# Reordering the first projections, the split of Wo and the last half block of a transformer layer

**Profile.** One profiled execution on the slowest core, in us unless ns is written; L12 is line 12 of the kernel. 1 busy time (PEld: TensorE's weight loads), 2 busy tenths in 40 slices (PEclk: granted clock), 3 DMA queues, 4 the chain that ended last, 5 costly groups with the idle time before them and its releaser, 6 DMA issues.

```text
span 1065.7 us, 19618 instructions
## 1 busy us (share of the span) xinstructions
PE 1014.2 (95%) x7006; PEld 934.0 (88%) x7006; DVE 754.8 (71%) x2119; ACT 663.3 (62%) x1415; POOL 395.2 (37%) x480
## 2 busy tenths in 40 slices
PE   7799999999999999999999899998999999999995
PEld 6689888888878898888888799997999999999884
DVE  6778766787776787667777654347645778788894
ACT  5877767777767776677777542333334566666683
POOL 2544454545364445444554400000370122322232
PEclk8999999999999999999999999999999999999998
DMA  9500000000000000000002106664573232232231
GB/s 285 141 2 16 2 15 16 11 6 16 15 2 16 15 17 1 16 16 1 17 11 80 36 31 225 228 228 155 195 251 82 42 60 41 42 59 41 35 46 20
DMA packets 51376, 67.44 MB, mean 63 GB/s; under 512 B 9168, under 2 KB 47056, under 8 KB 50128
## 3 DMA queue, kind: packets, MB, share of 16 engines
q1 hardware_dynamic: 44128, 56.74, 16.6%
q0 software_dynamic: 7152, 9.46, 5.6%
HBM read 42.79 MB, written 23.40 MB: 62 GB/s over the span
## 4 chain that ended last, share of the span: by engine, by line
PE 69%; issue 10%; DVE 10%; ACT 5%; POOL 5%; DVEq 0%; DMA 0%; POOLq 0%; ACTq 0%
PE scores L1440 6%; PE scores L1441 5%; PE scores L1442 5%; PE shared L1440 5%; PE shared L1442 5%; PE shared L1441 5%; PE flip L1523 5%; PE summed L1440 4%; PE summed L1441 4%; PE summed L1442 4%; PE mixed L1440 3%; PE mixed L1441 3%; PE mixed L1442 3%; PE flip L1440 3%; PE flip L1442 3%
## 5 line engine op out<-in xcount | busy, mean ns | idle before, releaser
L531 POOL TENSOR_TENSOR probs<-probs,rinv 128x256 f32<-128x256 f32 (+3 forms) x252 | 177.1, 734 | 175.9 <-DVE rinv L992 175.9
L968 DVE CUSTOM_DVE_ANT_0 probs<-scores,mask 128x256 f32<-128x256 f32 (+3 forms) x252 | 118.9, 489 | 74.6 <-issue 74.6
L659 ACT ACTIVATE probs<-probs,nbias,rq 128x256 f32<-128x256 f32 (+3 forms) x252 | 164.0, 652 | 0.0
L595 POOL DMA_INDIRECT out<-y,meta x39 | 66.4, 1704 | 191.8 <-DVE y L1279 187.0
L514 POOL TENSOR_TENSOR rq<-ssq,power 128x4 f32<-128x4 f32 x80 | 82.2, 1028 | 97.5 <-DVE ssq L977 97.5
L883 DVE TENSOR_TENSOR pT_lo<-flip,pT_hi 128x512 fp32r<-128x512 f32 x160 | 103.8, 681 | 20.3 <-ACT pT_hi L665 20.1
L883 DVE TENSOR_TENSOR ew_lo<-resident,ew_hi 128x1024 fp32r<-128x1024 f32 (+3 forms) x114 | 112.8, 991 | 1.0 <-ACT ew_hi L675 0.8
L665 ACT ACTIVATE pT_hi<-flip 128x512 fp32r<-128x512 f32 x160 | 88.8, 595 | 20.9 <-PE flip L1523 20.5
L675 ACT ACTIVATE ew_hi<-resident 128x1024 fp32r (+6 forms) x114 | 97.8, 873 | 4.9 <-PE shared L1442 2.5
L675 ACT ACTIVATE h_hi<-h 128x512 fp32r<-128x512 f32 (+1 forms) x96 | 53.7, 559 | 69.5 <-DVE h L1021 69.5
L1440 PE MATMUL scores<-kT_hi,qT_lo 128*128 128x128 f32 (+3 forms) x256 | 88.6, 346 | 8.1 <-DVE rowmax L968 5.1
(11 more groups left out here) (243 smaller groups left out, 3364.3 us busy)
## 6 DMA issues: line engine op xcount, KB each, us to landing
resident<-experts SPq DMA_DIRECT2D x9, 1920.0 KB, 8.5
slots_dram<-rows_out SPq DMA_DIRECT2D x2, 2120.0 KB, 18.7
xb<-x2n_dram SPq DMA_DIRECT2D x16, 256.0 KB, 7.1
out<-y SPq DMA_DIRECT2D x16, 256.0 KB, 2.2
xb<-slots_dram SPq DMA_DIRECT2D x16, 256.0 KB, 3.2
x_tok<-x SPq DMA_DIRECT2D x16, 128.0 KB, 2.5
probs<-Wq SPq DMA_DIRECT2D x8, 256.0 KB, 6.1
wo_raw<-Wo SPq DMA_DIRECT2D x4, 512.0 KB, 8.8
```

Of the source, the lines that this page charges most:

```text
L531: pool.tensor_tensor(row, row, scale, ALU.mult).then_inc(s_probs, 1)
L595: pool.indirect_dma_start(out=out, out_offset=bass.IndirectOffsetOnAxis(ap=meta[:, r, EXPERTS:META].bitcast(mybir.dt.int32), axis=0), in_= ...
L659: nc.scalar.activation(row, row, ACT.Exp, bias=nbias[:, u, h:h + 1], scale=rq[:, s % KV, h:h + 1], accum_out=rowsum[:, u, h:h + 1]).then_i ...
L968: nc.vector.tensor_tensor_reduce(out=probs_of(s, h), in0=scores[p % 2][:, 0:n_keys], in1=mask[:, SEQ - n_keys:SEQ], scale=1.0, scalar=-3.0 ...
```

**Timings so far.**

- median of three runs: 1066.79 us (1065.37 to 1068.11)
- the profiled execution, its own time: 1067.48 us
- span of the profiled execution: 1065.7 us
- busy: TensorE, VectorE, ScalarE, GpSimd: 95%, 71%, 62%, 37%
- mean granted clock of TensorE: 0.988

**Task.**

```python
def attention(x):                       # x = layernorm(input)
    q = rms_norm(heads(x @ Wq), gq)     # Wq: 256 x 2048
    k = rms_norm(heads(x @ Wk), gk)     # Wk: 256 x 512
    v = heads(x @ Wv)                   # Wv: 256 x 512
    p = softmax(causal(q @ k.T * D ** -0.5))
    return (p @ v) @ Wo                 # Wo: 2048 x 256

def ffn(x):                             # x = layernorm(after attention)
    s = sigmoid(x @ w_router.T)         # top 2 of 8, weights normalised
    y = sum(w_e * ((silu(x @ wg[e].T) * (x @ wu[e].T)) @ wd[e].T) for e in top2)
    return y + sum((silu(x @ sg[j].T) * (x @ su[j].T)) @ sd[j].T for j in range(2))

x = x + attention(layernorm(x))
x = x + ffn(layernorm(x))
```

**Change tried.**

- The fills of tile 0 come in another order: QT before KT, and V as the last of them instead of in step 2. The pieces of Wk, Wq and Wv are loaded in the order of that use, and the gains are loaded after the fourth piece.
- The low halves of the last four pieces of Wq (8 to 11) are made by GpSimd instead of VectorE.
- The 12, 6 and 16 transposes of stir become 4 and 2 matmuls; none stand behind the projections.
- The pieces of Wo are split in steps 3 to 6, one in each, instead of two each in steps 1 and 2. Their raw form lies in the parts of the K and V buffers that the third tile is the first to write, and TensorE waits for one piece at a time.
- VectorE sums the squares of K of tile 1 at the start of step 2.
- In the last half block VectorE makes the low half of the down weights before it scales the result of the block before, and TensorE runs three matmuls that nobody reads ahead of its down projection. In every half block TensorE transposes each part as soon as it is there, and begins the down products after the first part.

The diff, with little of its context:

```diff
--- before
+++ after
@@ -20,6 +20,7 @@
 LAG = 2
+WARM_END = 3
 NEG = -1.0e30
@@ -40,7 +41,7 @@
     if g == 2:
-        return ([] if t % QT else [("V", t, 0)]) + ([("Q", t + 1, 0)] if more else [])
+        return ([] if t % QT or t == 0 else [("V", t, 0)]) + ([("Q", t + 1, 0)] if more else [])
     return [("Q", t + 1, 1)] if more else []
@@ -50,7 +51,7 @@
-FIRST_FILLS = [("XT", 0, 0), ("K", 0, 0), ("Q", 0, 0), ("Q", 0, 1), ("KT", 0, 0), ("QT", 0, 0)]
+FIRST_FILLS = [("XT", 0, 0), ("K", 0, 0), ("Q", 0, 0), ("Q", 0, 1), ("QT", 0, 0), ("KT", 0, 0), ("V", 0, 0)]
 FILLS = FIRST_FILLS + [f for s in range(ALL_STEPS) for f in early(s) + middle(s) + late(s)]
@@ -70,11 +71,11 @@
 SBUF_AT = 16512
-PIECE_COLS = [0, 1024, 1536, 2048, 2560, 512]
+PIECE_COLS = [0, 1024, 1536, 512, 2048, 2560]
 PIECES, WO_PIECES = KT * len(PIECE_COLS), 4
 SPLIT_AT = {0: [10, 11]}
-WO_SPLIT_AT = {1: [0, 1], 2: [2, 3]}
-WARM = (12, 6, 16)
+WO_SPLIT_AT = {3: [0], 4: [1], 5: [2], 6: [3]}
+WARM = (4, 2)
 NORMS = [("x", 0), ("x", 1)] + [n for t in range(TILES) for n in (
@@ -178,7 +179,12 @@
         REST_AT = Q_AT + 8224 + 512
-        wo_raw = nc.alloc_sbuf_tensor_at("wo_raw", [P, HEADS * HID], F32, offset=REST_AT)
+        KT_AT = REST_AT + 4 * (2 * HEADS * P + 2 * HEADS * HID)
+        wo_k = [nc.alloc_sbuf_tensor_at(f"wo_k{i}", [P, KV, SEQ], F32, offset=KT_AT + 8192 * i) for i in range(2)]
+        wo_v = [nc.alloc_sbuf_tensor_at(f"wo_v{i}", [P, QT, KV * D], F32, offset=KT_AT + 8192 * (2 + i))
+                for i in range(2)]
+        wo_raw = [t[:, 2:4, :].rearrange("p t (a n) -> p (t a) n", n=HID) for t in wo_v]
+        wo_raw += [t[:, :, 2 * P:4 * P] for t in wo_k]
@@ -240,6 +246,7 @@
         s_w_hi, s_w_lo = sem("s_w_hi"), sem("s_w_lo")
+        s_w_lo_too = sem("s_w_lo_too")
         s_wo_raw = [sem(f"s_wo_raw{n}") for n in range(WO_PIECES)]
@@ -263,7 +270,7 @@
         def wo_columns(t, n):
-            return t[:, n * 4:n * 4 + 4, :].rearrange("p h n -> p (h n)")
+            return t[:, n * 4:n * 4 + 4, :]
@@ -381,17 +388,17 @@
             load_x(0)
-            sp.dma_start(gains[:, 0:1], gq).then_inc(s_gain, 16)
-            sp.dma_start(gains[:, 1:2], gk).then_inc(s_gain, 16)
             for n in range(PIECES):
                 load_piece(n)
-                if n == 5:
+                if n == 3:
+                    sp.dma_start(gains[:, 0:1], gq).then_inc(s_gain, 16)
+                    sp.dma_start(gains[:, 1:2], gk).then_inc(s_gain, 16)
+                if n == 7:
                     load_x(1)
             for n in range(WO_PIECES):
-                sp.dma_start(wo_raw[:, n * 1024:(n + 1) * 1024].rearrange("p (h n) -> p h n", h=4),
-                             wo[n * 4 * P:(n + 1) * 4 * P, :].rearrange("(h p) n -> p h n", p=P)
+                sp.dma_start(wo_raw[n], wo[n * 4 * P:(n + 1) * 4 * P, :].rearrange("(h p) n -> p h n", p=P)
                              ).then_inc(s_wo_raw[n], 16)
@@ -513,6 +520,12 @@
+            def split_low_too(n):
+
+                pool.wait_ge(s_w_hi, n + 1)
+                high_, lo_ = columns(n)
+                pool.tensor_tensor(lo_, raw[:, n, :], f32(high_), ALU.subtract).then_inc(s_w_lo_too, 1)
+
             def normalise_keys(t):
@@ -533,9 +546,13 @@
             normalise_keys(0)
+            split_low_too(8)
+            rms_scale(("Q", 0, 0))
+            split_low_too(9)
+            rms_scale(("Q", 0, 1))
             layernorm_scale(1)
-            rms_scale(("Q", 0, 0))
-            rms_scale(("Q", 0, 1))
+            split_low_too(10)
+            split_low_too(11)
             for s in range(ALL_STEPS):
@@ -611,8 +628,7 @@
                 act.wait_ge(s_wo_raw[n], 16)
-                nc.scalar.activation(wo_columns(wo_hi, n), wo_raw[:, n * 1024:(n + 1) * 1024], ACT.Copy
-                                     ).then_inc(s_wo_hi, 1)
+                nc.scalar.activation(wo_columns(wo_hi, n), wo_raw[n], ACT.Copy).then_inc(s_wo_hi, 1)
@@ -628,6 +644,8 @@
                     c = t % QT * P
+                    if t == 2:
+                        act.wait_ge(s_wo_lo, WO_PIECES)
                     nc.scalar.activation(kT_hi[:, :, c:c + P], src[:, :].rearrange("p (g k) -> p g k", g=KV),
@@ -667,8 +685,6 @@
                 act.wait_ge(s_mixed, s + 1)
-                if s == 0:
-                    act.wait_ge(s_wo_lo, WO_PIECES)
                 nc.scalar.activation(oT_hi[:, g * GW:(g + 1) * GW], mixed[:, :], ACT.Copy).then_inc(s_oT_hi, 1)
@@ -701,15 +717,20 @@
                 split_high(n)
-            for n, f in enumerate((("K", 0, 0), ("Q", 0, 0), ("Q", 0, 1))):
-                tokens(f)
-                square(f)
-                if n == 0:
-                    split_high(6)
-                split_high(7 + n)
+            tokens(("K", 0, 0))
+            square(("K", 0, 0))
+            split_high(6)
+            tokens(("Q", 0, 0))
+            split_high(7)
+            high(("QT", 0, 0))
+            tokens(("Q", 0, 1))
             act.wait_ge(s_gscale, 1)
             high(("KT", 0, 0))
-            high(("QT", 0, 0))
+            split_high(8)
+            square(("Q", 0, 0))
+            split_high(9)
+            high(("V", 0, 0))
+            square(("Q", 0, 1))
@@ -889,7 +910,7 @@
                 dve.wait_ge(s_wo_hi, n + 1)
-                low(wo_columns(wo_lo, n), wo_raw[:, n * 1024:(n + 1) * 1024], wo_columns(wo_hi, n), s_wo_lo)
+                low(wo_columns(wo_lo, n), wo_raw[n], wo_columns(wo_hi, n), s_wo_lo)
@@ -954,9 +975,6 @@
             layernorm_stats(x_tok[:, 0, :], 0)
-            dve.wait_ge(s_gain, 32)
-            nc.vector.scalar_tensor_tensor(out=gscale[:, :], in0=gains[:, 0:1], scalar=sqrt(D),
-                                           in1=gains[:, 1:2], op0=ALU.mult, op1=ALU.mult).then_inc(s_gscale, 1)
             apply_x(0)
@@ -999,8 +1017,6 @@
                 dve.wait_ge(s_oT_hi, s + 1)
-                if s == 0:
-                    dve.wait_ge(s_wo_lo, WO_PIECES)
                 low(oT_lo[:, g * GW:(g + 1) * GW], mixed[:, :], oT_hi[:, g * GW:(g + 1) * GW], s_oT)
@@ -1189,24 +1205,31 @@
             sum_squares(("K", 0, 0))
+            dve.wait_ge(s_gain, 32)
+            nc.vector.scalar_tensor_tensor(out=gscale[:, :], in0=gains[:, 0:1], scalar=sqrt(D),
+                                           in1=gains[:, 1:2], op0=ALU.mult, op1=ALU.mult).then_inc(s_gscale, 1)
             split_low(6)
             split_low(7)
+            lower(("QT", 0, 0))
+            lower(("KT", 0, 0))
             sum_squares(("Q", 0, 0))
-            split_low(8)
+            lower(("V", 0, 0))
             sum_squares(("Q", 0, 1))
-            split_low(9)
             next_x(1)
-            lower(("KT", 0, 0))
-            lower(("QT", 0, 0))
                 keys = keys_of(m) if m >= 0 else 0
+                first = ("K", 1, 0) if s == 2 else None
+                if s == 3:
+                    dve.wait_ge(s_w_lo_too, 4)
                 row_max(s, 0)
                 exp_bias(s, 0)
+                if first:
+                    sum_squares(first)
                 if g == 0 and t + 1 < TILES:
@@ -1216,13 +1239,11 @@
                     for f in middle(s - 1):
-                        if f in TOK_NO:
+                        if f in TOK_NO and f != first:
                             sum_squares(f)
                 exp_bias(s, 1)
-                for n in SPLIT_AT.get(s, ()):
-                    split_low(n)
                 for n in WO_SPLIT_AT.get(s, ()):
@@ -1392,6 +1413,8 @@
                         results(n - 1, 2, before_)
+                if n == END - 1:
+                    half_piece_low(n, mine, "down")
                 if n > HALF0:
@@ -1428,7 +1451,6 @@
                 before_, mine = mine, following
-            half_piece_low(END - 1, before_, "down")
             for part in range(2):
@@ -1456,8 +1478,8 @@
                 pe.wait_ge(s_oT, t * KV + g + 1)
-                if t == 0 and g == 0:
-                    pe.wait_ge(s_wo_lo, WO_PIECES)
+                if t == 0:
+                    pe.wait_ge(s_wo_lo, g + 1)
                 if t and g == 0:
@@ -1488,11 +1510,13 @@
                     if t == 0:
-                        pe.wait_ge(s_w_lo, 12)
+                        pe.wait_ge(s_w_lo, 8)
                     last = project(to, t, KV * D)
                 elif kind == "Q":
-                    if t == 0:
-                        pe.wait_ge(s_w_lo, (4, 6, 8, 10)[g])
+                    if t == 0 and g < 2:
+                        pe.wait_ge(s_w_lo, 4 + 2 * g)
+                    elif t == 0:
+                        pe.wait_ge(s_w_lo_too, 2 * g - 2)
                     last = project(to, t, KV_COLS + g * GW)
@@ -1507,6 +1531,8 @@
                     pe.wait_ge(s_low, TURNED_NO["QT", s // KV, g] + 1)
+                if p == 0:
+                    pe.wait_ge(s_low, TURNED_NO["KT", 0, 0] + 1)
                 if p >= 2:
@@ -1591,17 +1617,13 @@
                 for _ in range(n):
```

(19 more changed lines are left out.)

**Estimate beforehand.** TensorE, 95% busy, was taken as the bound. At the start 6.5 us gained, less 1 and 0.5, left 5; the end gave 2.2; the sum of 7.2 us meant 1059.6 us. Predicted 1059.5 us, range 1054 to 1065.

**Outcome.** New time over old: 0.9917, so faster.

| | before | after |
|---|---|---|
| median | 1067.45 us (4 runs, 1065.37 to 1068.15) | 1058.6 us (4 runs, 1057.66 to 1060.31) |
| the profiled execution, its own time | 1067.48 us | 1060.31 us |
| span of the profiled execution | 1065.7 us | 1058.6 us |

The ratio of after to before is 0.9917 with a 95% interval of 0.9903 to 0.9931: 8.9 us faster, against 7.2 us forecast. The profiled execution of the changed kernel is the slowest of its four, so its span shows 7.1 us of the gain and not 8.9.

The account below looks back on a forecast made before the run.

Parts of the forecast that it names:

- The 4.6 us for V: Step 2: TensorE's 4.6 us wait for V's low half, queued behind Wo's halves, was to go.
- The low clock in the window of 20 to 25 us: Start, behind the wait for the first turned queries: clock 0.50 lost some 2.5 us, most of which was to go.
- Wo in steps 3 to 6: Steps 3 to 6: the halves of Wo moved there were to cost perhaps 1 us again, an estimate.
- GpSimd's four new low halves: Start: these might delay the scaling of the first probabilities by 0.5 us, an estimate.
- The end: Last half block: earlier low half of the down weights 1.2 us, last products faster with matmuls in the gap 1.0; together 2.2.
- The case against: Before K: fewer stirs let the clock fall, 24 matmuls at double 0.43 us add 10.3 us, about 1070 us; slower chance 0.08.

**Why the prediction was right.**

The main cause: V's low half no longer waits behind Wo's. TensorE stood 4.6 us for it in step 2, and the lower clock behind that wait cost about 1.7 us more (an estimate from the granted clock, 0.65 and 0.93 in the two windows of 4 us behind it). With V's projection and Wo's split both put back, the wait was 3.6 us again, with 1.7 us of lower clock around it, and the kernel took 1062.97 us instead of 1058.6, so these two moves hold 4.4 of the 8.9 us (4.9 by the ratios). The second cause is the end, 2.4 us in the trace; with the half blocks alone put back the kernel took 1062.42 us, 3.8 more, of which the trace shows 2.1 at the end and 0.4 in the half blocks ahead of it. The forecast had the main wait and both terms of the end in the right place. That its sum came so near is in part luck, since one term failed and another that it did not have made up for it.

- **The 4.6 us for V, forecast to go: they went.** The forecast gave V's new place and Wo's later split as one cause, and did not say which matters. They are two cures for one wait. With V back in step 2 and Wo left late, the wait was 0.9 us and the kernel took 1060.92 us; with Wo back in steps 1 and 2 and V left early there was no such wait, and it took 1059.01. By these medians V's early projection alone would nearly have done.
- **The low clock in the window of 20 to 25 us, forecast to give back most of 2.5 us: wrong in its place.** The stretch up to the split of tile 1's input won 1.06 us in all. TensorE now waits 2.1 us for a row maximum, since VectorE works at V's low half and at sums and statistics ahead of it (with V back in step 2 the wait was 1.4 us), and the granted clock in the same window is 0.72. Whether it falls there differs by execution: in the four profiles that share this front, with that wait in each, the split of tile 1's input begins at 24.51 us where the clock stayed at 1.00 and at 25.81, 25.90 and 26.20 where it fell. What the forecast left out made up for it: the lower clock behind the wait for V, worth 1.7 us, went with that wait.
- **Wo in steps 3 to 6, forecast to cost 1 us: 1.1 us.** The fourth low half of Wo (1.21 us on VectorE) meets GpSimd's scaling of the probabilities, which takes 3.38 us instead of 2.33; TensorE waits 1.9 us instead of 0.9. With that piece moved to step 5 this scaling took 2.33 us again and 0.6 of the 1.1 us went; the other 0.5 is open. In the profiled execution the clock fell behind this wait and cost 1.4 us more; with the same front and only the end of the kernel altered it did not fall, in either of two profiles.
- **GpSimd's four new low halves, forecast to delay the first scaling by 0.5 us: no delay.** The first scaling begins 3.21 us behind the split of tile 1's input in both kernels (30.08 after 26.87, and 29.02 after 25.81), and GpSimd stood idle for 3.57 us ahead of it.
- **The end, forecast at 1.2 us for the earlier low half and 1.0 for the clock: 1.0 and 1.3.** The reason given for the clock was wrong in part: the three matmuls are not needed for it, and the shorter gap was enough. Without them the products still took 0.12 us, with TensorE's gap at 1.4 us, in the one profile taken; with the old order and 2.4 us of gap they took 0.21 us, in both profiles.
- **The case against, a fall of the clock at K for want of the old transposes, priced at 10.3 us: no such loss came, and the price was wrong.** It doubled products of 0.43 us that already ran at the lower level: in the kernel before, with eighteen transposes ahead of them, 128x512 products started 0.43 us apart until about 12 us after the start and 0.23 us apart behind that, until the next fall of the clock. With six, they started 0.43 us apart at first in four of seven profiles and 0.23 us apart from the first one in three. It hardly mattered which: where V comes early, the first scores began at 17.71 and 17.75 us with K fast from the start, and at 17.51, 17.52 and 17.90 us with K slow at first, since TensorE waits for weights, keys and queries in between, 2.8 to 2.9 us with K fast and 1.2 to 1.5 us with K slow.

The sum was 7.2 us, and 8.9 were measured (7.4 to 10.4 by the interval of the ratio). The traces account for about 8.4: 1.1 ahead of tile 1, 4.9 from there to tile 3's input without the chance fall of the clock, 0.3 in the half blocks, and 2.1 at the end with the 0.3 us that the last DMA took back. What is left is within the spread of the runs, and its cause stays open. The order of the first fills, the fewer transposes, GpSimd's low halves and the early sum for K were not put back by themselves, so what each of them is worth is not shown; with V and Wo both back the stretch from tile 1's input to tile 2's was 29.5 us against 30.6 in the kernel before, so together they hold about 1 us there, by one profile each.

**What to carry to other kernels.**

A wait that a profile puts down to one low half can be the queue ahead of it: here moving the waiting work removed it, moving the work ahead of it left 0.9 of 4.6 us, and doing both gained 0.4 us over the first and 2.3 over the second. When a wait of TensorE is priced, look at the clock in the windows behind it as well, since here a wait of 4.6 us cost 1.7 us more in clock, and one of 1.9 us cost 1.4 more in one execution. To judge a small edit of a queue, compare one mark per tile between traces; by the total alone, spreads of 2 us between executions would have hidden a cost of 1 us.

**What the runs showed of the hardware.**

- A subtraction of VectorE with both inputs in SBUF and GpSimd's multiplication slow each other. Beside one low half of Wo (1.21 us), four scalings took 2.52 us instead of 1.48, and 3.38 instead of 2.33: 1.05 us more each time. In the kernel before, a GpSimd instruction beside two of them, the scaling of the keys, took 2.10 us instead of 1.04, and one of the two subtractions took 2.06 us instead of 1.21. The Trainium skill, "SBUF — State Buffer", section "Who interferes with whom", says that a VectorE instruction with two SBUF inputs contends with a GpSimd instruction that reads SBUF, and calls the shared pair of ports an exclusive lock. The added 1.05 us, of the 1.21 that the subtraction lasts, agree.
- The granted clock reads 1.00 in the windows of the first 12 us whether the 128x512 products there take 0.43 us or 0.23. Two products that follow each other, by their starts, in the changed kernel and in the run with Wo's fourth piece in step 5:

```profile
8.41 0.63 PE L1464 MATMUL shared<-w_hi,xnT_hi 128*128 128x512 f32 x1
8.84 0.63 PE L1462 MATMUL shared<-w_hi,xnT_lo 128*128 128x512 f32 x1
...
8.02 0.40 PE L1464 MATMUL shared<-w_hi,xnT_hi 128*128 128x512 f32 x1
8.26 0.40 PE L1462 MATMUL shared<-w_hi,xnT_lo 128*128 128x512 f32 x1
```

  For the lower level at the start the distance of the products is the better sign. The Trainium skill, "TensorE: Matmul & The Clock Gate", section "Wait — 56ns, not 53.3ns?", gives 426.7 ns from start to start for 512 columns at 1.2 GHz and 215.7 at 2.4. The 0.43 us of the trace agrees, and its 0.23 us lies within 0.02 of the other.
- Whether the clock falls behind a given wait is not fixed. Behind the same 1.9 us in step 6 it fell to 0.51 in one execution and stayed at 1.00 in three (the end without its matmuls, the half blocks as before, V back in step 2). Behind the same 2.15 us for a row maximum it stayed at 1.00 in one of four profiles with the same front.
